# Counting edges by chunks of 125 instead of rows of 375, in passes of eight products

### What does this kernel compute?

```python
# x (1250, 512); 20000 random edges taken both ways, and 1250 loops: 41250 in all
src = concatenate([_s, _d, arange(1250)]); dst = concatenate([_d, _s, arange(1250)])
_o = argsort(dst, stable=True); src = src[_o]; dst = dst[_o]
...
neigh = segment_sum(h[src], dst, num_segments=n) * inv_deg      # layer 0, three times
...
agg = segment_sum(vals[:, None] * x[col], row, num_segments=N)  # layer 1, same edges
```

### Which lines change?

Rows of 375 edges still hold the codes, but the least and greatest code are taken for each chunk of 125, so a window's bounds are chunks. A pass is eight chunks and the ring has eight code tiles. The tile number comes from a rounding (two operations) instead of nine comparisons. The closing product of zeros has 2 columns instead of 500. VectorE makes the first 75 local tiles in three operations instead of 50 in two.

```diff
...
 SUPERS = 110
 SUB = 3
 CHUNKS = SUPERS * SUB
-STRIDE = 3
-PAD = (STRIDE - 1) * SUB
-SPARE = STRIDE * SUB
-FRONT = 50
+STRIDE = 8
+PAD = STRIDE - 1
+SPARE = STRIDE
+FRONT = 75
 SHARE = 5
 W = 500
 WINDOWS = N * T // W
...
         self.local_hot = sb("local_hot", [P, CHUNKS + PAD + SPARE, P], BF16)
         self.counts = sb("counts", [P, 3, T, W // T], F32)
         self.square = sb("square", [P, 2, P], F32)
-        self.code_hot = sb("code_hot", [P, STRIDE * SUB, W], BF16)
+        self.code_hot = sb("code_hot", [P, STRIDE, W], BF16)
         self.zeros = sb("zeros", [P, P], BF16)
-        self.marks = sb("marks", [SUPERS, 6, WINDOWS], F32)
-        self.few = sb("few", [128, 8], F32)
+        self.marks = sb("marks", [SUPERS, 3, WINDOWS], F32)
+        self.meets = sb("meets", [SUPERS, 2, SUB, WINDOWS], F32)
+        self.few = sb("few", [128, 18], F32)
         self.line = sb("line", [1, 6, WINDOWS], F32)
         self.bounds = sb("bounds", [1, 2, WINDOWS], I32)
...
     nc = c.nc
     srcf, dstf, tile, local = (m.f[:, k, :] for k in range(4))
     code = dstf
-    least, most, rowno, up, down = (m.few[0:SUPERS, k:k + 1] for k in range(5))
-    wbase, low, high, meets = (m.marks[:, k, :] for k in range(4))
-    marks = m.marks[:, 4:6, :].rearrange("p a w -> p (a w)")
-    ends = m.few[0:2 * WINDOWS, 5:6]
+    least, most, number, up, down = (m.few[0:SUPERS, SUB * k:SUB * k + SUB] for k in range(5))
+    wbase = m.marks[:, 0, :].unsqueeze(1).to_broadcast([SUPERS, SUB, WINDOWS])
+    meets, side = (m.meets[:, k] for k in range(2))
+    marks = m.marks[:, 1:3, :].rearrange("p a w -> p (a w)")
+    ends = m.few[0:2 * WINDOWS, 15:16]
+    wide = lambda x: x.unsqueeze(2).to_broadcast([SUPERS, SUB, WINDOWS])
     last, first, rows, before, bases, ones = (m.line[:, k, :] for k in range(6))
     loaded_x, loaded_e, const, iota, step, turned, maxed = map(c.semaphore, (
         "loaded_x", "loaded_e", "const", "iota", "step", "turned", "maxed"))
-    LOCAL, CODE = 2 + (T - 1) + 1, 2 + (T - 1) + 2
-    MARKS = CODE + 2 + 7
-    CHUNKED = MARKS + 6
+    LOCAL, CODE = 2 + 2 + 1, 2 + 2 + 2
+    MARKS = CODE + 2 + 10
     with nc.Block() as block:
         @block.sync
         def _(sp):
...
         def _(pool):
             nc.gpsimd.memset(c.ident[:], 0.0).then_inc(const, 1)
             nc.gpsimd.memset(c.ones[:], 1.0).then_inc(const, 1)
-            nc.gpsimd.iota(wbase, [[W, WINDOWS]], base=0, channel_multiplier=0,
+            nc.gpsimd.iota(m.marks[:, 0, :], [[W, WINDOWS]], base=0, channel_multiplier=0,
                            allow_small_or_imprecise_dtypes=True).then_inc(const, 1)
-            nc.gpsimd.iota(rowno, [[0, 1]], base=0, channel_multiplier=1,
+            nc.gpsimd.iota(number, [[1, SUB]], base=0, channel_multiplier=SUB,
                            allow_small_or_imprecise_dtypes=True).then_inc(const, 1)
             pool.wait_ge(const, 4)
             nc.gpsimd.affine_select(out=c.ident[:], in_=c.ident[:], compare_op=ALU.not_equal, fill=1.0, base=0,
...
             link(nc.vector.tensor_copy(srcf, m.ends[:, 0, :]))
             link(nc.vector.tensor_copy(dstf, m.ends[:, 1, :]))
-            link(nc.vector.tensor_scalar(tile, srcf, float(P), None, ALU.is_ge))
-            for j in range(2, T):
-                link(nc.vector.scalar_tensor_tensor(tile, srcf, float(P * j), tile, ALU.is_ge, ALU.add))
+            link(nc.vector.tensor_scalar(tile, srcf, 1.0 / P, -float(P // 2) / P, ALU.mult, ALU.add))
+            link(nc.vector.tensor_scalar(tile, tile, float(3 * 2 ** 22), float(-3 * 2 ** 22), ALU.add, ALU.add))
             link(nc.vector.scalar_tensor_tensor(local, tile, float(-P), srcf, ALU.mult, ALU.add))
             link(nc.vector.scalar_tensor_tensor(code, dstf, float(T), tile, ALU.mult, ALU.add))
-            link(nc.vector.tensor_reduce(most, code, AX.X, ALU.max))
-            link(nc.vector.tensor_reduce(least, code, AX.X, ALU.min))
+            chunks = code.rearrange("p (j e) -> p j e", j=SUB)
+            link(nc.vector.tensor_reduce(most, chunks, AX.X, ALU.max))
+            link(nc.vector.tensor_reduce(least, chunks, AX.X, ALU.min))
             v.wait_ge(const, 5)
-            link(nc.vector.tensor_scalar(low, wbase, most, None, ALU.is_le))
-            link(nc.vector.tensor_scalar(high, wbase, float(W - 1), least, ALU.add, ALU.is_ge))
-            link(nc.vector.tensor_tensor(meets, low, high, ALU.mult))
-            link(nc.vector.tensor_scalar(up, rowno, 1.0, None, ALU.add))
-            link(nc.vector.tensor_scalar(down, rowno, -1.0, float(SUPERS), ALU.mult, ALU.add))
-            link(nc.vector.tensor_scalar(marks[:, 0:WINDOWS], meets, up, None, ALU.mult))
-            link(nc.vector.tensor_scalar(marks[:, WINDOWS:], meets, down, None, ALU.mult))
+            link(nc.vector.tensor_scalar(least, least, float(1 - W), None, ALU.add))
+            link(nc.vector.tensor_scalar(up, number, 1.0, None, ALU.add))
+            link(nc.vector.tensor_scalar(down, number, -1.0, float(CHUNKS), ALU.mult, ALU.add))
+            link(nc.vector.tensor_tensor(meets, wbase, wide(most), ALU.is_le))
+            link(nc.vector.tensor_tensor(side, wbase, wide(least), ALU.is_ge))
+            link(nc.vector.tensor_tensor(meets, meets, side, ALU.mult))
+            link(nc.vector.tensor_tensor(side, meets, wide(up), ALU.mult))
+            link(nc.vector.tensor_reduce(marks[:, 0:WINDOWS], side.rearrange("p j w -> p w j"), AX.X, ALU.max))
+            link(nc.vector.tensor_tensor(side, meets, wide(down), ALU.mult))
+            link(nc.vector.tensor_reduce(marks[:, WINDOWS:], side.rearrange("p j w -> p w j"), AX.X, ALU.max))
             v.wait_ge(turned, 6)
             for k in range(6):
                 to = (m.lcol if k < 3 else m.gcol)[:, 0:CHUNKS].rearrange("p (s j) -> p s j", j=SUB)
...
             link(nc.vector.tensor_copy(m.line[:, 0:2, :].rearrange("p a w -> p (a w)"), c.ps[0:1, 7, 0:2 * WINDOWS]))
             link(nc.vector.tensor_scalar(last, last, 1.0, None, ALU.max))
-            link(nc.vector.tensor_scalar(first, first, -1.0, float(SUPERS), ALU.mult, ALU.add))
+            link(nc.vector.tensor_scalar(first, first, -1.0, float(CHUNKS), ALU.mult, ALU.add))
             link(nc.vector.scalar_tensor_tensor(first, last, -1.0, first, ALU.add, ALU.min))
             link(nc.vector.tensor_tensor(rows, last, first, ALU.subtract))
-            link(nc.vector.tensor_scalar(rows, rows, 1.0, 1.0 / STRIDE, ALU.add, ALU.mult))
+            link(nc.vector.tensor_scalar(rows, rows, (STRIDE - 1) / 2, 1.0 / STRIDE, ALU.add, ALU.mult))
             link(nc.vector.tensor_scalar(rows, rows, float(2 ** 23), float(-2 ** 23), ALU.add, ALU.add))
             link(nc.vector.tensor_scalar(rows, rows, float(STRIDE), None, ALU.mult))
             link(nc.vector.tensor_tensor(last, first, rows, ALU.add))
...
             link(nc.vector.tensor_tensor(before, before, last, ALU.subtract))
-            link(nc.vector.tensor_scalar(m.bounds[:, 1, :], before, float(SUB), float(CHUNKS), ALU.mult, ALU.add))
+            link(nc.vector.tensor_scalar(m.bounds[:, 1, :], before, float(CHUNKS), None, ALU.add))
             link(nc.vector.scalar_tensor_tensor(bases, first, 512.0, last, ALU.mult, ALU.add))
-            link(nc.vector.tensor_scalar(m.bounds[:, 0, :], bases, float(SUB), None, ALU.mult))
+            link(nc.vector.tensor_copy(m.bounds[:, 0, :], bases))
         @block.tensor
         def _(pe):
...
     def bounds(engine, w):
         both = engine.value_load(m.bounds[0:1, 0, w:w + 1], min_val=0, max_val=512 * CHUNKS - 1)
         made = engine.value_load(m.bounds[0:1, 1, w:w + 1], min_val=0, max_val=(CHUNKS + PAD) * (WINDOWS + 1))
-        return (engine.snap(both >> 9).with_bounds(min_val=0, max_val=CHUNKS - SUB), engine.snap(both & 511).with_bounds(min_val=SUB, max_val=CHUNKS + PAD), made)
+        return (engine.snap(both >> 9).with_bounds(min_val=0, max_val=CHUNKS - 1), engine.snap(both & 511).with_bounds(min_val=1, max_val=CHUNKS + PAD), made)
     with nc.Block() as block:
         @block.gpsimd
...
         @block.vector
         def _(v):
-            for k in range(0, FRONT, FRONT // 2):
-                to = m.local_hot[:, k:k + FRONT // 2, :]
-                nc.vector.tensor_tensor(to, m.iota[:, 0:P].unsqueeze(1).to_broadcast([P, FRONT // 2, P]),
-                                        m.lcol[:, k:k + FRONT // 2].unsqueeze(2).to_broadcast([P, FRONT // 2, P]),
+            for k in range(0, FRONT, FRONT // 3):
+                to = m.local_hot[:, k:k + FRONT // 3, :]
+                nc.vector.tensor_tensor(to, m.iota[:, 0:P].unsqueeze(1).to_broadcast([P, FRONT // 3, P]),
+                                        m.lcol[:, k:k + FRONT // 3].unsqueeze(2).to_broadcast([P, FRONT // 3, P]),
                                         ALU.is_equal).then_inc(fronted, 1)
             for w in range(WINDOWS):
                 first, end, made = bounds(v, w)
-                with v.Fori(first, end, STRIDE * SUB) as r:
```

(14 more changed lines are left out.)

### Where does the old version spend its time?

The page is one execution under the profiler, slowest core; times in us unless marked ns, Lnnn a source line. Parts: engine busy times, 40 slices in busy tenths (PEclk is TensorE's granted clock), DMA queues, the critical chain, the costliest instruction groups (busy, mean ns, idle before and its releaser), DMA issues. The chain is left out here.

```text
span 1696.8 us, 21421 instructions
## 1 busy us (share of the span) xinstructions
PE 1517.0 (89%) x7082; PEld 1214.2 (72%) x7082; DVE 842.4 (50%) x1591; ACT 562.3 (33%) x1088; POOL 469.1 (28%) x470
## 2 busy tenths in 40 slices
PE   3778789989999997896998898999998999979996
PEld 1344488769989886774676675689887978658775
DVE  7888655564322335325456543254445243355464
ACT  4830221331110200443555552433331322143431
POOL 5999100221120100243112210221210500027364
PEclk9999999999999998997999999999999999979998
DMA  2042210240010001206230002401000100033667
GB/s 69 4 79 38 77 53 1 67 131 25 1 56 1 0 1 50 87 1 149 74 112 25 25 1 51 111 29 47 26 1 8 50 26 1 1 98 97 184 105 158
DMA packets 88681, 89.91 MB, mean 53 GB/s; under 512 B 47158, under 2 KB 59320, under 8 KB 88457
## 3 DMA queue, kind: packets, MB, share of 16 engines
q1 hardware_dynamic: 81222, 80.42, 16.5%
q0 software_dynamic: 7360, 8.17, 3.0%
HBM read 53.84 MB, written 30.77 MB: 50 GB/s over the span
## 5 line engine op out<-in xcount | busy, mean ns | idle before, releaser
L1705 PE MATMUL ps<-mix_split,mix_hid 128*125 128x512 f32 (+1 forms) x780 | 186.7, 398 | 4.4 <-DVE routed_y L2492 4.4
L1705 PE MATMUL ps<-graph_w,graph_xt 128*125 128x512 f32 x720 | 176.9, 404 | 10.3 <-PEq L82 5.8
L1705 PEld LDWEIGHTS ps<-mix_split,mix_hid 128*125 128x125 f32 (+1 forms) x780 | 145.6, 188 | 40.4 <-DVE routed_y L2492 5.7
L1705 PEld LDWEIGHTS ps<-graph_w,graph_xt 128*125 128x125 f32 x720 | 136.3, 191 | 44.7 <-issue 6.0
L237 POOL TENSOR_SCALAR local_hot<-iota,lcol 125x125 bf16<-125x125 int16 x228 | 153.7, 694 | 17.7 <-POOLq L124 17.7
L254 DVE TENSOR_SCALAR code_hot<-iota,gcol 125x500 bf16<-125x500 int16 x450 | 144.9, 394 | 22.0 <-PE ps L281 21.3
L1705 PE MATMUL ps<-mix_y,mix_split 128*128 128x416 f32 (+1 forms) x792 | 152.9, 352 | 1.2 <-ACT routed_spare L2364 1.2
L1705 PEld LDWEIGHTS ps<-mix_y,mix_split 128*128 128x128 f32 x792 | 148.3, 188 | 4.0 <-ACT routed_spare L2364 1.6
L1513 PE MATMUL ps<-attention_probs,attention_v 125*128 125x250 f32 (+3 forms) x352 | 130.5, 454 | 0.5
L281 PE MATMUL ps<-code_hot,local_hot 125*125 125x500 bf16 x450 | 120.0, 409 | 5.0 <-DVE code_hot L254 4.2
L281 PEld LDWEIGHTS ps<-code_hot,local_hot 125*125 x450 | 61.7, 137 | 63.0 <-issue 28.5
(11 more groups left out here) (403 smaller groups left out, 2473.7 us busy)
## 6 DMA issues: line engine op xcount, KB each, us to landing
mix_raw<-in_L_ffn_W SPq DMA_DIRECT2D x16, 512.0 KB
mix_raw<-in_L_ffn_w SPq DMA_DIRECT2D x16, 512.0 KB, 5.2
adj<-counts SPq DMA_DIRECT2D x25, 218.8 KB
adj<-turned_counts SPq DMA_DIRECT2D x1, 5468.8 KB
sorted_rows<-attention_empty SPq DMA_DIRECT2D x10, 521.0 KB
routed_taken<-sorted_rows SPq DMA_DIRECT2D x5, 1042.0 KB, 5.2
turned_counts<-graph_other SPq DMA_DIRECT2D x20, 218.8 KB
first_nat<-in_L_gnn_Ws_neigh SPq DMA_DIRECT2D x3, 1024.0 KB
```

What stands on the lines that cost most here:

```text
L1705: ins = nc.tensor.matmul(ps, l, r, start=(k == 0), stop=(k == len(pairs) - 1))
```

### How fast was the old version?

| what | before |
| --- | --- |
| time, median of 3 (us) | 1702.24 (1700.94 to 1705.88) |
| the profiled execution's own time (us) | 1698.58 |
| span of the profile (us) | 1696.8 |
| granted clock of TensorE, mean | 0.96 |
| PE busy | 1517.0 us, 89% |
| DVE busy | 842.4 us, 50% |
| code tiles made (L254) | 450, mean 394 ns |
| products of them (L281) | 450, mean 409 ns |
| local tiles by GpSimd (L237) | 228, mean 694 ns |
| count stage, from its first local tile to the next stage's first product | 20.35 to 201.31 us |

### What was predicted before the run?

TensorE was taken to set the pace of the count stage, with VectorE close behind. Two fewer products and half the closing product's saving gave 0.57 us a window, 14 us over 25: 1702.2 - 14 = 1688 us, range 1682 to 1695.

### Faster or slower?

Change in run time: -0.48%.

| | before | after |
| --- | --- | --- |
| time (us), median of 13 runs each | 1701.37 (1695.95 to 1705.88) | 1693.34 (1686.31 to 1697.54) |
| ratio to before, 95% interval | | 0.9952 [0.9941, 0.9963] |
| the profiled execution's own time (us) | 1698.58 | 1687.05 |
| span of the profile (us) | 1696.8 | 1685.3 |
| code tiles and products of the count stage | 450 | 400 |

The account below looks back on a forecast made before the run.

Parts of the forecast that it names:

- the closing product: End of each count-stage window: falls from 0.41 us to about 0.2, of which half was counted as saved.
- the start: Ahead of the windows: nothing won, with 4.3 us less for comparisons against about 1 and 3.4 us more.
- The main cause of the gain: Count-stage windows: TensorE sets the pace; 16 products and tiles in place of 18 save 0.47 us a window.
- the third front operation: VectorE ahead of the windows: one more front operation costs half of 6.74 us, 3.4 us.
- the wider marks: Ahead of the windows: wider marks cost about 1 us.
- the sum of the windows: Count stage: 0.57 us saved per window, 14 us over 25 windows.
- this step: Count stage, 20 to 201 us: no other stage overlaps, so what a window loses the program loses.
- The strongest way to a slower kernel: Count-stage windows meeting more than 16 chunks: third pass of about 2.2 us each, time 1743 us; chance of slower 0.02.

### Why was the prediction right, and where its sum was off?

The forecast was 1688 us, 14 under before, from a count stage that gets shorter by that much and a program that passes all of it on. Measured were 1693.3 us, 8 under before. The direction was right and the time lay inside the range of 1682 to 1695, but the amount was too large by 6 us: the closing product was counted at 2.5 us and brought none, the start brought 0.5 that was not counted, and the part of the program behind the stage took back 4.

**The main cause of the gain held.** TensorE's pace per window set the count stage, and a window now holds 16 products in two passes, not 18. The forecast took 0.47 us per window off for two products; the trace after shows 0.25 off the first pass (2.46 to 2.21) and 0.23 off the second (2.12 to 1.89), 0.48 in all. VectorE stayed behind TensorE as forecast (5.26 us busy, 0.88 idle per window). A window fell from 6.50 us to about 6.04, and the stage end from 201.31 to 189.27 us, 12.0 us.

The passes needed the rest of the change, though, and the forecast did not have that. With the chunk bounds and the passes of eight alone the stage end moved by only 6.8 us (to 194.51) and the time by 1.2 (ratio 0.9992 [0.9977, 1.0008]). There the ninth window, which needs the first window's bank back, waited 5.35 us for ScalarE's counts (1.12 in the kernel before). With rounding and the narrow closing product added the stage end came to 190.36, with the third front operation to 189.27. Of the 12.0 us, then, 6.8 are the passes by themselves, 4.2 are mostly rounding, and 1.1 are the front tiles, of which the last is hardly more than two profiles of one kernel differ (0.8).

**The closing product was worth nothing.** The forecast counted half of its 0.21 us, 0.10 per window, 2.5 us in all. But from the start of the closing product to the next opening it is 1.52 us with 500 columns and with 2. With the changed kernel's closing product made wide again the time was 1692.9 us, against 1693.3. A shorter instruction in front of a fixed way through the sequencer only lengthens the idle time behind it. Once, behind the last window, the narrow product saves 0.2 us. With this term at zero the windows save 11.8 us by the forecast's own terms, and the trace shows 11.5.

**The start was forecast right to 0.5 us, but its parts are worth something else than it said.** The forecast had 4.3 us less for rounding, 1 more for the wider marks and 3.4 more for the third front operation, nothing in all. The first opening came at 28.34 instead of 28.84 us. It came at 24.55 with rounding alone on the kernel before, at 29.78 with chunk bounds and passes alone, and at 25.52 in the changed kernel with 50 front tiles; so the terms were 4.3 us, 0.9 and 2.8 by these openings, near what was forecast. But the 3.4 us of the third front operation were no loss. With 50 front tiles TensorE idled 5.73 us at the ninth window and not 2.11, for a bank that ScalarE empties only behind its own local tiles and moments, the stage ended no sooner (190.36 us) and the time was the same within noise (1693.8). And rounding alone was worth 4.4 us of time (ratio 0.9974). So it is in part luck that the sum of the windows held: it says nothing of the bank, and the front tiles that it counts as a cost are what kept the ninth window from waiting.

**What the stage lost, the program did not lose.** The forecast let every microsecond of the stage come off the time, and this step failed. Behind the stage the program is the same, yet its part (the span less the start of the next stage's first product) took 1501.6 us on average after and 1496 to 1498.5 before. One part of that is shown outright. TensorE's program is 100 instructions shorter in front of everything else. In layer 1 it now stops for 1.60 us after three of twenty products, put down to "issue", which means that it waits for nothing that the profile shows; no profile with the longer program has that stop. From the first of these products to the next run it takes 3.90 us, against 2.13 before: 1.8 us. In three of the six profiles with the stop the granted clock also fell behind it, 3.3 to 3.5 us after the first of the twenty products; it fell there in none of the other eight. In one, 17 products took 3.25 us at a mean clock of 0.58, where they took 1.97 us at 1.00 without that. The two rows (start and end, length, busy time of TensorE, its weight loads, VectorE, ScalarE and GpSimd, then granted clock, share and rate of DMA):

```profile
1460.80:1463.80 3.00, 3.00 (x17) 3.00 (x17) 0.00 (x0) 2.24 (x5) 0.00 (x0) 0.58 0.00 0
```

```profile
1460.60:1463.60 3.00, 3.00 (x20) 2.31 (x20) 0.00 (x0) 2.57 (x6) 0.00 (x0) 1.00 0.00 0
```

That is one to two more microseconds in these profiles. With 100 instructions put back where TensorE was idle the stop vanished, and the time fell to 0.9929 of before [0.9915, 0.9943], 11.5 to 12 us: as much as the stage had lost, with an interval of 10 to 14. The part behind fell to 1498.0 us. So the missing 4 us come from the shorter program in front.

Where they fall is known only in part. From the first of the twenty products to the next run it is 4.61 us on average over the six profiles with the stop and 2.13 to 2.14 in the five without. These 2.5 us are the only loss of which all six have a share; their parts behind are 1500.9 and 1496.7 us on average, 4.2 apart, so 1.7 us are not placed. Over the whole part behind, TensorE's clock was at its lower level for 129 to 155 us with the stop, 142 on average, and for 128 to 145 without, 136 on average. Single profiles of one kind scatter by 6 to 10 us, while the kernel before with the narrow closing product alone, which has no stop, had a part behind of 1499.3 us.

The trace shows what the engine waits for. In each of the six profiles with the stop a packet of the instruction queue starts within 0.2 us of the first of the twenty products. It lands 0.8 us behind that product where the clock stayed up, and 1.2 to 1.4 us behind it where the clock fell. The fourth product starts 1.25 to 1.42 us after the landing. In the five profiles without the stop one packet more had come by then, and the products run on across the landing near them. So the stop is a wait for instructions, as far as the order of events can show it. The queue on the page after (packets, MB, share):

```profile
q8 instruction: 62, 1.02, 0.2%
```

That is 1.02 MB in 62 packets, 16.4 KB each. Both kernels have 62, so what differs is when they come and not how many. The Trainium skill, "Runtime: NRT & Kernel Launch", section "Instruction fetch mechanics", says that an engine's instructions stream in blocks of 16 KiB, 256 instructions, that crossing a boundary is mostly hidden, and that a taken branch to a place outside the loaded window must wait for its block. The packets agree with the size of a block. The stop agrees with the branch: the products stand right behind a choice of two bodies for the neighbour sum, of which the second is jumped over (`many` is read from memory).

```python
with pe.If(many < 1):
    program(False)
with pe.Else():
    program(True)
```

That the jump makes this place sensitive is argued, not shown. That the amount of code in front decides on the stop is shown, for the two amounts that were tried.

**The strongest way to a slower kernel** was a third pass per window, 1743 us. It didn't happen: 400 products are 25 windows of two passes of eight, so no window took more than 16 chunks.

### What carries over to other kernels?

Count a loop by the starts of its instructions, and take nothing for an instruction whose follower starts at a fixed distance behind its start: 0.21 us off a closing product gave 0.00 per window. Try the parts of a change alone before one of them gets the credit: the passes alone gave 1.2 us of time, in part because another engine then held a bank. When a change makes a long unrolled program shorter or longer, compare the unchanged code behind it too, for idle time put down to issue that one version has and the other hasn't. If a saving shows in the stage and not in the time, such a stop can be moved by code placed where the engine is idle; here that was worth 4 us on top of the 8 that the change had brought.

### What was not expected of the hardware?

- Unchanged code ran 4 to 5 us slower once 100 instructions in front of it were gone, and as fast as before with 100 put back. TensorE stopped for 1.60 to 2.27 us in the middle of a run of products, waiting for no other engine but, by the packets of its queue, for its instructions.
- A stop of 2.27 us was followed by a stretch at a mean granted clock of 0.58, one of 1.60 us by a clock of 1.00. The three stops of 1.95 us or more had a low stretch behind them, the three of 1.60 or 1.61 us had none.
- The same kernel has its low stretches at other places from one execution to the next: 41 and 51 us of them in the same 300 us of two profiles of the kernel before. A pair of profiles is too little to judge a part by: in the first pair the parts behind were 1495.5 and 1496.0 us, while the means over runs were 4 to 5 us apart.
